# LayerNorm reciprocal roots: a power on GpSimd in place of a ScalarE square root and a VectorE reciprocal

**Profile.** How to read it: one execution, slowest core, us unless ns; L and a number is a source line. 1 busy time by engine, 2 the same in 40 slices (tenths; PEclk the granted TensorE clock), 3 DMA queues, 4 the chain that set the end, 5 groups by cost and what they waited for, 6 DMA issues and landing times.

```text
span 571.1 us, 9237 instructions
## 1 busy us (share of the span) xinstructions
PE 534.5 (94%) x3538; PEld 473.5 (83%) x3538; DVE 338.6 (59%) x843; ACT 228.5 (40%) x485; POOL 158.3 (28%) x122
## 2 busy tenths in 40 slices
PE   3999999999999999989879967999989999999996
PEld 2699999966999999757767656899776888888896
DVE  5946763565467635784568892045758555555563
ACT  1660003445400034574675558801665222223312
POOL 2407675400077707237132365010110000000000
PEclk9999999999999999979978988999999999999999
DMA  8100003000000033020000000000000000000002
GB/s 308 42 15 2 1 13 128 1 1 0 1 2 1 1 111 104 9 73 2 0 1 2 0 0 2 2 1 0 1 2 0 1 1 1 1 1 1 1 2 75
DMA packets 9052, 12.99 MB, mean 23 GB/s; under 512 B 2689, under 2 KB 6913, under 8 KB 8753
## 3 DMA queue, kind: packets, MB, share of 16 engines
q1 hardware_dynamic: 7248, 11.48, 6.0%
q10 hardware_dynamic: 1696, 0.72, 0.4%
q0 software_dynamic: 64, 0.20, 0.1%
HBM read 11.35 MB, written 1.05 MB: 22 GB/s over the span
## 4 chain that ended last, share of the span: by engine, by line
PE 87%; DVE 6%; ACT 4%; issue 1%; DMA 1%; ACTq 0%; SPq 0%; DVEq 0%
PE bank L605 19%; PE bank L958 10%; PE bank L697 7%; PE bank L699 7%; PE bank L698 7%; PE bank L568 4%; PE bank L574 3%; PE bank L668 3%; PE bank L898 3%; PE bank L642 3%; PE bank L932 3%; PE bank L552 2%; PE bank L618 2%; DVE X_tm L1616 2%; PE bank L593 2%; PE bank L682 1%
## 5 line engine op out<-in xcount | busy, mean ns | idle before, releaser
L432 POOL TENSOR_TENSOR ring<-band,pw 128x640 f32<-128x640 f32 x54 | 84.6, 1592 | 110.0 <-PE bank L605 93.1
L605 PE MATMUL bank<-ring,G 128*128 128x128 f32 x960 | 107.5, 275 | 0.0
L605 PEld LDWEIGHTS bank<-ring,G 128*128 128x128 f32 x960 | 107.4, 192 | 0.0
L1259 ACT ACTIVATE sil<-bank,b 128x512 f32<-128x512 f32 x64 | 43.6, 688 | 84.5 <-PE bank L699 84.4
L1733 DVE SCALAR_TENSOR_TENSOR act<-bank,b,sil 128x512 f32<-128x512 f32 x64 | 47.5, 750 | 33.9 <-ACT sil L1259 33.9
L432 DVE TENSOR_TENSOR ring<-band,pw 128x640 f32<-128x640 f32 x42 | 58.1, 1416 | 12.5 <-PE bank L605 12.5
L958 PEld LDWEIGHTS bank<-W,act 128*128 128x128 f32 x512 | 60.8, 192 | 2.6 <-issue 0.5
L958 PE MATMUL bank<-W,act 128*128 128x128 f32 x512 | 61.0, 275 | 0.0
L697 PE MATMUL bank<-xl,W1h 128*128 128x512 f32 x128 | 53.1, 415 | 0.0
L1743 DVE SCALAR_TENSOR_TENSOR X_tm<-bank,routing,X_tm 128x128 f32<-128x128 f32 x128 | 36.0, 344 | 28.0 <-PE bank L958 28.0
L698 PE MATMUL bank<-xh,W1l 128*128 128x512 f32 x128 | 50.6, 395 | 0.0
(11 more groups left out here) (230 smaller groups left out, 982.4 us busy)
## 6 DMA issues: line engine op xcount, KB each, us to landing
W1r<-in_W SPq DMA_DIRECT2D x8, 256.0 KB, 2.7
band<-in_band SPq DMA_DIRECT2D x4, 480.0 KB, 7.9
band<-in_band SPq DMA_DIRECT2D x1, 1920.0 KB, 7.4
W<-in_W SPq DMA_DIRECT2D x1, 1024.0 KB, 4.9
out<-fin SPq DMA_DIRECT2D x4, 256.0 KB, 2.2
x_in<-in_x SPq DMA_DIRECT2D x2, 256.0 KB, 3.8
x_in<-in_x ACTq DMA_DIRECT2D x2, 256.0 KB, 4.4
betw<-in_betw SPq DMA_DIRECT2D x1, 512.0 KB, 3.6
```

What stands on the lines that cost most here:

```text
L432: return eng.tensor_tensor(ring[:, (layer * NG + g) % RING].rearrange("p k (c w) -> p k c w", c=GC), band[:, g].unsqueeze(2).to_broadcast( ...
L605: ins = pe.matmul(p[:, i * P:(i + 1) * P], G[:, g, kh * B:kh * B + P], ring[:, (layer * NG + g) % RING, kh], start=(kh == 0), stop=(kh == ...
L1259: empties(act.activation(sil[:, n % 2, f], ps(key)[:], ACT.Silu, bias=b1[:, e, f:f + 1]), key)
```

**Timings so far.**

| what | value |
|---|---|
| time of the profiled execution | 572.88 us |
| its span in the trace | 571.1 us, 9237 instructions |
| PE (TensorE matmul) busy | 534.5 us, 94% |
| DVE (VectorE) busy | 338.6 us, 59% |
| ACT (ScalarE) busy | 228.5 us, 40% |
| POOL (GpSimd) busy | 158.3 us, 28% |
| chain that ended last | PE 87%, DVE 6%, ACT 4% |
| mean granted TensorE clock | 0.976 of full speed |
| square roots of the LayerNorms | 16, median 298 ns |
| reciprocals of the LayerNorms | 16, median 166 ns |

**Reference program.**

```python
def _ln_t(v, eps=1e-05):
    m = jnp.mean(v, axis=-1, keepdims=True)
    s = jnp.var(v, axis=-1, keepdims=True)
    return (v - m) / jnp.sqrt(s + eps)

x = x + _L0_conv_ref(_gn(x), ...)
x = _L1_conv_ref(x, ...)
t = _to_tokens(x)
t = t + _L2_attn_ref(_ln_t(t), ...)
t = t + _L2_ffn_ref(_ln_t(t), ...)
t = t + _L3_attn_ref(_ln_t(t), ...)
t = t + _L3_ffn_ref(_ln_t(t), ...)
x = _from_tokens(t, x)
```

**Change tried.** GpSimd computes `(variance + 1e-5) ** -0.5` for four tiles at a time in two instructions with a semaphore between them. The square roots, the reciprocals and the table loads around them go. The calls of the new `rstd` stand at places in GpSimd's list that the diff shows; the order of its additions (`add_up`) and of `low_half` changes with them.

```diff
@@ -277,6 +277,7 @@
         b2proj = sb("b2proj", [P, P])
         eps5 = sb("eps5", [P, 1])
         eps15 = sb("eps15", [P, 1])
+        neg_half = sb("neg_half", [P, 1])
         unused = sb("unused", [P, 1])
         insT = sb("insT", [P, 16])
         rmod = sb("rmod", [P, E8])
@@ -335,7 +336,8 @@
         wqp_high = sem("wqp_high")
         eps_set = sem("eps_set")
         ln_var = sem("ln_var")
-        ln_std = sem("ln_std")
+        ln_rstd = sem("ln_rstd")
+        ln_shifted = sem("ln_var_shifted")
         ln_scaled = sem("ln_scaled")
         normed_act = sem("normed_act")
         normed_dve = sem("normed_dve")
@@ -456,6 +458,8 @@
             pool.dma_start(pw[0][:], a["pw0"]).then_inc(dma["pw0"], 16)
             pool.memset(eps5[:], 1e-5).then_inc(eps_set, 1)
             pool.memset(eps15[:], EPS_LIN).then_inc(eps_set, 1)
+            pool.memset(neg_half[:], -0.5).then_inc(eps_set, 1)
+            pool.wait_ge(eps_set, 3)
             pool.memset(G[:, :, 0:2 * B], 0.0).then_inc(pads_zeroed, 1)
             pool.memset(G[:, :, (HP - 2) * B:], 0.0).then_inc(pads_zeroed, 1)
             for s in range(2):
@@ -472,6 +476,14 @@
                         pool.wait_ge(dma["band0"], 64)
                     ring_free(pool, layer, g)
                     band_build(pool, layer, g).then_inc(band_pool, 1)
+            def rstd(stage, s):
+
+                tiles = slice(TPS * s, TPS * s + TPS)
+                pool.wait_ge(ln_var, stage * NS + s + 1)
+                pool.tensor_scalar(sd[:, tiles], mv[:, tiles, 1], 1e-5, None, ALU.add).then_inc(ln_shifted, 1)
+                pool.wait_ge(ln_shifted, stage * NS + s + 1)
+                pool.tensor_tensor(rs[:, tiles], sd[:, tiles], neg_half[:].to_broadcast([P, TPS]), ALU.pow).then_inc(ln_rstd, 1)
+
             def split(high, low, whole):
 
                 pool.tensor_copy(high, whole).then_inc(split_high, 1)
@@ -482,6 +494,8 @@
             for e in range(E8):
                 pool.wait_ge(dma[f"W1_{e % 2}"], 16 * (e // 2 + 1))
                 split(W1h[:, e], W1l[:, e], W1r[:, e % 2]).then_inc(split_W1, 1)
+            for s in range(NS):
+                rstd(0, s)
             pool.wait_ge(dma["late"], 32)
             split(Weh, Wel, We).then_inc(split_We, 1)
 
@@ -504,16 +518,18 @@
 
             pool.memset(V3[:, :, P:P + 1], 1.0).then_inc(ones_set, 1)
 
-            def low_half(stage):
-
-                for s in range(NS):
-                    wait(pool, emptied(("LT", stage, s)))
-                    t = slice(s * SEG, (s + 1) * SEG)
-                    pool.tensor_tensor(xl[:, t], xnT[:, t], xh[:, t].bitcast(F32), ALU.subtract).then_inc(split_x, 1)
-
-            low_half(1)
+            def low_half(stage, s):
+
+                wait(pool, emptied(("LT", stage, s)))
+                t = slice(s * SEG, (s + 1) * SEG)
+                pool.tensor_tensor(xl[:, t], xnT[:, t], xh[:, t].bitcast(F32), ALU.subtract).then_inc(split_x, 1)
 
             for s in range(NS):
+                rstd(1, s)
+            for s in range(NS):
+                low_half(1, s)
+
+            def add_up(s):
                 for i in range(TPS):
                     wait(pool, emptied(("eo", TPS * s + i, 1)))
                 total = half_sum[:, TPS * s:TPS * s + TPS]
@@ -521,7 +537,17 @@
                     if e > 1:
                         pool.wait_ge(half_added, 3 * s + e - 1)
                     pool.tensor_tensor(total, part[:, s % 2, 0] if e == 1 else total, part[:, s % 2, e], ALU.add).then_inc(half_added, 1)
-            low_half(2)
+
+            add_up(0)
+            add_up(1)
+            rstd(2, 0)
+            rstd(2, 1)
+            add_up(2)
+            add_up(3)
+            rstd(2, 2)
+            rstd(2, 3)
+            for s in range(NS):
+                low_half(2, s)
             pool.wait_ge(dma["prep"], 14 * 16)
             for s in range(NS):
                 wait(pool, normed(2, s))
@@ -529,7 +555,14 @@
                 pool.tensor_tensor(xs, xs, b3o[:].unsqueeze(1).to_broadcast([P, TPS, P]), ALU.add).then_inc(biased, 1)
             wait(pool, filled(("qf", NJ - 1, NS - 1)))
             lay_biases(1, b2e)
-            low_half(3)
+            rstd(3, 0)
+            rstd(3, 1)
+            low_half(3, 0)
+            rstd(3, 2)
+            low_half(3, 1)
+            rstd(3, 3)
+            low_half(3, 2)
+            low_half(3, 3)
 
 
         @block.tensor
@@ -1077,11 +1110,6 @@
 
             act.wait_ge(eps_set, 2)
 
-            def std(stage, s):
-                act.wait_ge(ln_var, stage * NS + s + 1)
-                act.activation(sd[:, TPS * s:TPS * s + TPS], mv[:, TPS * s:TPS * s + TPS, 1], ACT.Sqrt,
-                               bias=eps5[:]).then_inc(ln_std, 1)
-
             def normalise(stage, s):
                 act.wait_ge(ln_scaled, stage * NS // 2 + s // 2 + 1)
                 for t in range(TPS * s, TPS * s + TPS):
@@ -1113,19 +1141,14 @@
             act.activation(w2qk[:], ps(key)[:, 0:P], ACT.Copy, scale=float(P) ** -0.5)
             empties(copy(w2vv[:, P:2 * P], ps(key)[:, P:2 * P]), key)
             conv_layer(1)
-            load_table(ACT.Sqrt)
+            load_table(ACT.Exp)
             turned_stream(0)
-            std(0, 0)
             turned_stream(1)
             turned_stream(2)
             normalise(0, 0)
-            std(0, 1)
             turned_stream(3)
 
             turned(0, 0)
-            std(0, 2)
-            std(0, 3)
-            load_table(ACT.Exp)
             for s in range(NS):
                 key = ("q2", s)
                 wait(act, filled(key))
@@ -1159,18 +1182,11 @@
                         copy(wqph[:, i], ps(("wqp", i))[:]).then_inc(wqp_high, 1)
                 if b >= 2:
                     turned_probs(b - 2)
-                if b == B:
-                    load_table(ACT.Sqrt)
-                    std(1, 0)
-
-            std(1, 1)
+
             normalise(1, 0)
             turned(1, 0)
-            std(1, 2)
             turned(1, 1)
             normalise(1, 2)
-            std(1, 3)
-            load_table(ACT.Exp)
             turned(1, 2)
             turned(1, 3)
             act.wait_ge(shifted, 1)
@@ -1202,15 +1217,10 @@
             weigh_experts(2)
 
             weigh_experts(3, range(TPS // 2))
-            std(2, 0)
-            std(2, 1)
             weigh_experts(3, range(TPS // 2, TPS))
             normalise(2, 0)
             turned(2, 0)
             turned(2, 1)
-            std(2, 2)
-            std(2, 3)
-            load_table(ACT.Exp)
             normalise(2, 2)
             for t in range(NT):
                 if t == TPS:
@@ -1224,7 +1234,7 @@
                     key = ("qf", j, s)
                     wait(act, filled(key))
                     empties(act.activation(qF[:, j, s * SEG:(s + 1) * SEG], ps(key)[:], ACT.Exp, scale=float(D3) ** -0.5), key)
-            load_table(ACT.Sqrt)
+            load_table(ACT.Silu)
 
             def turned_out3(s):
                 key = ("OT3", s)
@@ -1233,21 +1243,15 @@
 
             turned_out3(0)
             turned_out3(1)
-            std(3, 0)
             normalise(3, 0)
             turned_out3(2)
             turned(3, 0)
-            std(3, 1)
             turned_out3(3)
             turned(3, 1)
-            std(3, 2)
-            load_table(ACT.Silu)
 
             steps = expert_steps()
             for n, (e, s) in enumerate(steps):
                 if n == 1:
-                    std(3, 3)
-                    load_table(ACT.Silu)
                     normalise(3, 2)
                 if n in (2, 4):
                     turned(3, 1 + n // 2)
@@ -1425,8 +1429,7 @@
             def finish(stage, s):
 
                 tiles = slice(TPS * s, TPS * s + TPS)
-                dve.wait_ge(ln_std, stage * NS + s + 1)
-                settle(dve.reciprocal(rs[:, tiles], sd[:, tiles]))
+                dve.wait_ge(ln_rstd, stage * NS + s + 1)
                 if s % 2 == 0:
                     dve.scalar_tensor_tensor(out=shift_of[:, tiles], in0=mv[:, tiles, 0], scalar=-1.0, in1=rs[:, tiles],
                                              op0=ALU.mult, op1=ALU.mult).then_inc(ln_scaled, 1)
```

**Effect.** Run time went up by 0.66%.

The changed kernel took 577.05 us, the median of five runs (575.85 to 578.29 us), against 572.57 us for the kernel before beside it: a ratio of 1.0066, 95% interval 1.0035 to 1.0097. In a later comparison it was 575.39 us against 572.37 us, a ratio of 1.0053 (1.0038 to 1.0069). It is slower, by about 3 to 4.5 us.

What follows compares the result with a forecast made beforehand. TensorE was taken to bound the kernel nearly everywhere, with 14.5 us of waits for normalised tiles around the LayerNorms. Stages 0 to 3 summed as -1.2 - 0.7 + 1.6 - 1.0 = -1.3 us, giving 570.7 us, range 567.9 to 573.9 us.

Steps and rivals of the forecast that it cites:

- Stage 1: Stage 1 LayerNorm: reciprocals go, low halves leave the statistics but start together with VectorE's last normalisation; about 0.7 us faster.
- The size of the root: GpSimd's addition and power in stage 2: together an estimated 0.6 us, ahead of a 1.28 us subtraction.
- The strongest way to the other side: GpSimd's power takes 1.5 us or more, slowing stages 1 and 2 and halving stage 0's gain: about 574 us.
- Stage 2: Stage 2: low halves wait behind four roots, key features start about 344 us, third transpose 347.5 us; about 1.6 us slower.
- the table load saved there: Stage 2, ScalarE: saving the table load, over 1 us, buys nothing.
- Stage 0: Stage 0: ScalarE's 1.28 us table load goes, its small shift no longer runs beside GpSimd's weight subtraction; about 1.2 us faster.
- Stage 3: Stage 3: table loads before third group's normalisation and first gate go, TensorE's work covering part; about 1.0 us faster.

**Why the prediction was wrong.**

Forecast were 570.7 us, from -1.2, -0.7, +1.6 and -1.0 us in the four LayerNorm stages 0 to 3; the kernel took 577.05 us, above the range of 567.9 to 573.9 us. In the trace the stages came to -0.33, +3.60, +2.75 and -2.05 us. The direction failed in stage 1, and the size in the other three.

**The main cause** is where the change put the roots in GpSimd's in-order list, ahead of subtractions and additions that were ready earlier or that TensorE needed sooner. With the roots and powers kept and two places of that list changed (stage 1's subtractions only after VectorE's last normalisation, two of stage 2's subtractions ahead of the last two roots), the kernel took 569.33 us where the changed kernel took 575.39 us on the same chip and the kernel before 572.37 us: the order is worth 6.06 us. The power's latency is the second cause, and nearly as large: with a product in its place (0.20 instead of 1.03 us, so without a LayerNorm's values) the kernel with the bad order took 571.71 us against 572.87 us before, a ratio of 0.9969 where the changed kernel had 1.0053 and 1.0066. That is 4.8 to 5.6 us; in the trace 1.18 us of it lay in a stage 0 with a higher granted clock. The order without the late root cost less: with the old square roots and only the subtractions held back the kernel took 573.47 us, a ratio of 1.0017 (0.9986 to 1.0048). So the loss of 3 to 4.5 us was there only with both causes together; with either one taken away the kernel was faster than the one before.

**Stage 1, the step that failed.** The prediction saw that the low halves (GpSimd's subtractions) would start together with VectorE's last normalisation and gave that no price, nor did it price later roots in this stage; it booked 0.7 us of gain for reciprocals saved and for statistics left alone. From the second group's variance to the end of the last normalisation the stretch grew from 9.00 to 12.98 us. The later roots of the second and the fourth group cost 0.89 and 0.88 us; the work on the third group between them gained 0.68 us, about the gain that was booked; the normalisation beside three subtractions took 3.99 instead of 1.11 us, 2.88 us more. These add up to +3.97 us, of which 0.38 us came back before the first expert matmul. With the subtractions held back by one wait, and nothing else, stage 1 fell by 2.88 us.

The Trainium skill, page "SBUF — State Buffer", section "SBUF: two separate sides", states that a pair of ports which VectorE uses in some of its modes, or for a second input, is shared with GpSimd as an exclusive lock, and that whichever starts first holds it for its whole instruction. By that rule a normalising instruction in such a mode waits for a subtraction that started ahead of it, and the trace agrees: three of the four took 1.3 us, about the length of a subtraction, instead of 335 ns. What the prediction left out is that this repeats while GpSimd has a queue of ready work: three subtractions in a row held up three normalising instructions, one each.

**The size of the root.** Addition and power were estimated at 0.6 us, with no row for either. They took 0.23 and 1.04 us, and from the variance to the first use of the root 1.46 us go by, against 0.58 us for square root and reciprocal. The strongest way to the other side was tied to a power of 1.5 us or more, and gave 574 us. The power took 1.04 us, so its condition was not met; its mechanism, a root that comes late, was the second of the two causes.

**Stage 2, right mechanism, size off.** The prediction had all four roots ahead of the first low half, so that TensorE's key features would start late, at about 344 us, and 1.6 us would be lost. They started at 347.89 us, after a wait of 6.49 us. Counted from the first expert matmul of stage 1, so without the delay that stage 1 had already brought, they started 45.40 instead of 38.09 us in, 7.3 us later, where 5.4 us had been forecast. Two terms were small or missing: the root (above), some 0.8 us, and VectorE's statistics of the last group, 0.89 us later, as the second group's normalisation ran beside additions that had been held back for the roots too (5.21 instead of 3.06 us). The third transposition came 4.42 us later instead of 1.8 us, as the first four key features also took 4.35 us, in part at a lowered clock, instead of 3.7 us; 1.67 us of that came back by the next groups, and the stage lost 2.75 us. That the table load saved there buys nothing held: ScalarE had normalised the third group 5.3 us before TensorE came to it.

**Stage 0, right on ScalarE, not on the path.** The load went and the small shift took 0.13 us instead of 2.16 us; ScalarE's first copy of the queries came 1.31 us earlier, counted from the stage's first statistics. TensorE did not follow. It was on its own value matmuls at a lowered clock, in both kernels, as this timeline of the changed kernel shows:

```profile
246.47 2.05 PE L791 MATMUL bank<-xnT,w2qk 128*128 128x512 f32 x2 [0.73 <-issue]
248.31 1.06 PE L715 MATMUL bank<-ident,xn_tm 128*128 128x128 f32 x4
249.17 3.36 PE L798 MATMUL bank<-w2vv,xnT 128*128 128x256 f32 x8
...
253.66 1.89 PE L798 MATMUL bank<-w2vv,xnT 128*128 128x256 f32 x8
```

Eight such matmuls took 3.36 us behind the stage's first waits (1.06 and 0.73 us) and 1.89 us one group later; the granted clock between 238 and 262 us was 0.86 before and after. Of 1.2 us forecast 0.33 us came. In the traces of two variants of the changed kernel (one with only stage 2 reordered, one with a product for the power) the granted clock was 0.93 and the stage took 21.06 and 21.08 us; the first eight value matmuls took 2.04 and 1.99 us there instead of 3.36 us, which accounts for the difference. Why the clock was higher in those two is open.

The subtraction of the weights no longer met the small shift, but it met the fourth group's normalisation instead:

```profile
249.57 3.99 DVE L1438 TENSOR_SCALAR xn_tm<-X_tm,mv,rs 128x128 f32<-128x128 f32 x4 [1.41 <-POOL rs L485]
...
250.62 2.35 POOL L492 TENSOR_TENSOR Wel<-We,Weh 128x1024 fp32r<-128x1024 f32 x1
```

It took 3.99 us instead of 1.11 us, the same loss as in stage 1, and yet cost nothing here: it ended at 253.56 us, 2.7 us before TensorE transposed its tiles.

**Stage 3, better than forecast.** The table loads ahead of the third group's normalisation and of the first gate went, and TensorE's wait for that normalisation fell from 3.25 us before:

```profile
416.06 0.63 PE L682 MATMUL bank<-ident,xn_tm 128*128 128x128 f32 x4 [3.25 <-ACT xn_tm L1088]
```

to 0.23 us in the changed kernel:

```profile
418.74 0.63 PE L715 MATMUL bank<-ident,xn_tm 128*128 128x128 f32 x4 [0.23 <-ACT xn_tm L1116]
```

From the fourth group's variance to the third group's normalisation on ScalarE 0.08 us went by instead of 1.76 us, and that variance came 1.38 us earlier, counted from the first gate's matmul, as ScalarE's first gate no longer stood behind a table load. The prediction had TensorE's own work cover part of the loads; it covered none. One normalisation collided here too (2.06 instead of 1.11 us, for one subtraction), and TensorE waited 1.14 instead of 0.16 us for it. The two waits together make the 2.05 us that the stage gained, where 1.0 us had been forecast.

**What to carry to other kernels.**

Work moved to an idle engine is paid for in that engine's list: what stands behind the new wait is held back, and what was ready comes out in a burst the moment the wait ends, which is the moment the consumer starts too. Ask of each moved instruction who is behind it, who needs those first, and what the burst runs beside; a subtraction that is off the path can cost as much as the root that is on it, and the same collision costs nothing where its consumer comes later. Here two changes of order, with the same arithmetic, turned a ratio of 1.0053 into 0.9940.

**What the runs showed of the hardware that was not expected.**

A GpSimd power on four columns (128x4) took 1.03 to 1.05 us in all 16 cases, a product on the same shape 0.20 us, and an addition of a constant 0.22 to 0.23 us in 14 of 16 and 0.59 us in two. At this width the price is the function's, not that of starting an instruction.

A function table of ScalarE cost little more than the load: 1.28 us, 0.02 us behind the instruction ahead of it, and 0.01 us ahead of the next one where that was ready. The Trainium skill, page "ScalarE: Activation LUTs", section "What ACT_TABLE_LOAD costs", states a load of 1283 ns and a drain of about 1.38 us; the traces agree with the load and show no such idle time before or behind it.

The lowered clock is seen behind waits, and not alike in every execution. After the 6.49 us wait of the changed kernel key-feature matmuls started 0.43 us apart and then 0.23 us apart, TensorE's levels of 1.2 and 2.4 GHz. In the kernel with the old roots and held-back subtractions the stretch from 400 to 430 us had a granted clock of 0.94 against 1.00 in the kernel before and the changed one, and stage 3 took 74.88 instead of 73.42 us, though nothing there was edited.
